# Routed tiles of a mixture of experts add their weighted results to the rows in memory, and the last stage copies

## The diff under test

The spare rows and their zeros are added to x2 (128 rows behind the 4,096). The window stage also keeps each slot's weight and the row that it adds to; an empty slot's row is one of the spare ones. In the routed stage the weight enters y's scale, and in place of SyncE's store GpSimd issues an indirect DMA that adds y to the rows of x2, each behind the landing of the one before. The last stage copies x2's rows to the output, memory to memory, with eight DMAs on each of two queues.

```diff
@@ fused
+            for k in range(LB):
+                sp.dma_start(x2_dram[s["TOKENS"]:s["TOKENS"] + P, k * P:(k + 1) * P], zero[:, 0:P]).then_inc(filled, 16)
@@ window
+            pool.iota(past[:, :], [[0, 1]], base=s["TOKENS"], channel_multiplier=1, allow_small_or_imprecise_dtypes=True)\
+                .then_inc(router.drawn, 1)
...
             dve.tensor_copy(slot_row[:, :], ps_r[0][:, 0:NT])
+            dve.tensor_scalar(empty, ps_r[0][:, P:P + NT], 0.0, None, ALU.is_equal).then_inc(emptied, 1)
+            dve.tensor_copy(slot_weight, ps_r[0][:, P:P + NT])
+            dve.wait_ge(emptied, 1)
+
+            dve.scalar_tensor_tensor(slot_sum, empty, past[:, :], ps_r[0][:, 0:NT], ALU.mult, ALU.max)
@@ routed_tiles
-        @block.sync
-        def _(sp):
-            def store(pair, u):
-                sp.wait_ge(y_done, no(pair, u) + 2)
-                pass_waits(sp, s)
-                sp.dma_start(y_dram[bass.ds((2 * pair + u) * P, P), :], y[:, u, :]).then_inc(stored[u], 16)
...
-            run_skewed(pool, tiles, [(0, gather)])
+            def add(pair, u):
+                n = no(pair, u)
+                pool.wait_ge(y_done, n + 2)
+                pass_waits(pool, s)
+                pool.tensor_copy(sum_at[:, u, :], slot_sum[:, bass.ds(2 * pair + u, 1)]).then_inc(sum_row_done, 1)
+                pool.wait_ge(sum_row_done, n)
+
+                if not isinstance(pair, int) or n > 1:
+                    pool.wait_ge(added, 16 * n - 16)
+                pass_waits(pool, s)
+                pool.indirect_dma_start(out=x2_dram[:, :], out_offset=bass.IndirectOffsetOnAxis(ap=sum_at[:, u, :], axis=0),
+                                        in_=y[:, u, :], in_offset=None, compute_op=ALU.add).then_inc(added, 16)
+
+            run_skewed(pool, tiles, [(0, gather), (4, add)], peeled=3)
+            pool.wait_ge(added, 16 * tiles)
...
-                act.wait_ge(stored[u], 16 * pair + 16)
+                if not isinstance(pair, int) or pair > 0:
+                    act.wait_ge(added, 16 * no(pair, u) - 32)
                 act.activation(y[:, u, :], ps_y[:, u, :], ACT.Copy, scale=yscale[:, u, :]).then_inc(y_done, 1)
...
-                dve.tensor_tensor(yscale[:, u, :], hinv[:, u, :],
-                                  scales[:, bass.ds(e, 1), 2:3].rearrange("p a k -> p (a k)"), ALU.mult)\
-                   .then_inc(yscale_done, 1)
+                dve.scalar_tensor_tensor(yscale[:, u, :], hinv[:, u, :],
+                                         scales[:, bass.ds(e, 1), 2:3].rearrange("p a k -> p (a k)"),
+                                         slot_weight[:, bass.ds(2 * pair + u, 1)], ALU.mult, ALU.mult).then_inc(yscale_done, 1)
@@ combine is replaced by put_out
+def put_out(nc, s, x2_dram, out):
+    B, CH, HD = s["B"], s["CH"], s["HD"]
+    by_batch = x2_dram[0:s["TOKENS"], :].rearrange("(m b j) l -> b m (j l)", b=B, j=HD)
     with ExitStack() as c:
+        put = [c.enter_context(nc.semaphore(f"put{k}")) for k in range(2)]
         block = c.enter_context(nc.Block())
 
         @block.sync
         def _(sp):
+            for b in range(0, B, 2):
+                sp.dma_start(out[b, :, :].rearrange("(m j) l -> m (j l)", j=HD), by_batch[b]).then_inc(put[0], 16)
+            sp.wait_ge(put[0], 16 * (B // 2))
+
+        @block.scalar
+        def _(act):
+            for b in range(1, B, 2):
+                act.dma_start(out[b, :, :].rearrange("(m j) l -> m (j l)", j=HD), by_batch[b]).then_inc(put[1], 16)
+            act.wait_ge(put[1], 16 * (B // 2))
```

More of the change, by code:

```diff
@@ L690, in _ @@
             sp.dma_start(table[:, :].rearrange("(p n) a -> p (n a)", p=P), zero[:, :]).then_inc(filled, 16)
+            for k in range(LB):
+                sp.dma_start(x2_dram[s["TOKENS"]:s["TOKENS"] + P, k * P:(k + 1) * P], zero[:, 0:P]).then_inc(filled, 16)
             run_skewed(sp, H, [(6, store_x2), (7, store_xn), (8, store_xT), (LAG + 2, store_tile), (0, load_c), (3, load_again),
                                (LAG + 1, load_rows), (0, load_x), (LAG, load_tile), (1, load_kernel)], peeled=5)
-            sp.wait_ge(filled, 16)
+            sp.wait_ge(filled, 16 * (LB + 1))
             for u in range(2):
@@ L1051, in window @@
 def window(nc, s, first, tiles, shared_parts, shared_scales, ident, xT_dram, x2_dram, table, logits, slots, tops, pairs,
-           tile_expert, slot_row, routed_w):
+           tile_expert, slot_row, slot_weight, slot_sum, empty, routed_w):
     LB, F, L, FB, TILES, E, NT = (s[k] for k in ("LB", "F", "L", "FB", "TILES", "E", "SORTED_TILES"))
@@ L1072, in window @@
         h_turned, h_hi_done, hT_done, down_done, y_done = (sem(n) for n in ("h_turned", "h_hi", "hT", "down", "y"))
+        past = sb("past", [P, 1])
+        emptied = sem("emptied")
         cleared, placed, sent, table_loaded, table_turned = (
@@ L1127, in _ @@
                 .then_inc(router.drawn, 1)
-            pool.wait_ge(router.drawn, 8)
+            pool.iota(past[:, :], [[0, 1]], base=s["TOKENS"], channel_multiplier=1, allow_small_or_imprecise_dtypes=True)\
+                .then_inc(router.drawn, 1)
+            pool.wait_ge(router.drawn, 9)
             todo = [(k, t) for t in range(TILES) for k in range(2)]
@@ L1242, in keep_pairs @@
             def keep_pairs():
-                dve.wait_ge(router.drawn, 8)
+                dve.wait_ge(router.drawn, 9)
                 for k in range(2):
@@ L1272, in _, with routed_tiles @@
             dve.tensor_copy(slot_row[:, :], ps_r[0][:, 0:NT])
-def routed_tiles(nc, s, pairs, weights, scales, ident, xn_dram, slot_row, y_dram, tile_expert):
+            dve.tensor_scalar(empty, ps_r[0][:, P:P + NT], 0.0, None, ALU.is_equal).then_inc(emptied, 1)
+            dve.tensor_copy(slot_weight, ps_r[0][:, P:P + NT])
+            dve.wait_ge(emptied, 1)
+            dve.scalar_tensor_tensor(slot_sum, empty, past[:, :], ps_r[0][:, 0:NT], ALU.mult, ALU.max)
+def routed_tiles(nc, s, pairs, weights, scales, ident, xn_dram, slot_row, slot_weight, slot_sum, x2_dram, tile_expert):
     LB, F, L, FB, E = (s[k] for k in ("LB", "F", "L", "FB", "E"))
@@ L1288, in routed_tiles @@
         x = sb("x", [P, 2, L])
-        row_at = sb("row_at", [P, 2, 1], U32)
+        row_at, sum_at = sb("row_at", [P, 2, 1], U32), sb("sum_at", [P, 2, 1], U32)
         xT = sb("xT", [P, 2, 2, LB, P], F16)
@@ L1299, in routed_tiles @@
         ps_y = psum("ps_y", [P, 2, 512])
-        loaded, stored = [sem(f"loaded{u}") for u in range(2)], [sem(f"stored{u}") for u in range(2)]
+        loaded = [sem(f"loaded{u}") for u in range(2)]
+        added, sum_row_done = sem("added"), sem("sum_row_done")
         x_turned, xT_hi_done, xT_done = sem("x_turned"), sem("xT_hi_done"), sem("xT_done")
@@ L1433, in _ @@
             act.sem_inc(y_done, 2)
-            run_skewed(act, tiles, [(0, high_x), (2, keep_hT), (1, swish), (1, high), (2, result)])
+            run_skewed(act, tiles, [(0, high_x), (2, keep_hT), (1, swish), (1, high), (2, result)], peeled=2)
         @block.vector
@@ L1475, in _ @@
             run_skewed(dve, tiles, [(0, low_x), (1, hidden), (1, low)])
-def combine(nc, s, x2_dram, y_dram, slots, tops, out):
-    L, TILES, HD = s["L"], s["TILES"], s["HD"]
+def put_out(nc, s, x2_dram, out):
+    B, CH, HD = s["B"], s["CH"], s["HD"]
+    by_batch = x2_dram[0:s["TOKENS"], :].rearrange("(m b j) l -> b m (j l)", b=B, j=HD)
     with ExitStack() as c:
[L1484 to L1490, removed]
+        put = [c.enter_context(nc.semaphore(f"put{k}")) for k in range(2)]
         block = c.enter_context(nc.Block())
@@ L1543, in build @@
     kpad = nc.dram_tensor("kpad", [2, H, P + L], F32)
-    x2_dram = nc.dram_tensor("x2_rows", [s["TOKENS"], L], F32)
+    x2_dram = nc.dram_tensor("x2_rows", [s["TOKENS"] + P, L], F32)
     xn_dram = nc.dram_tensor("xn_rows", [s["TOKENS"], L], F32)
@@ L1547, in build @@
     table = nc.dram_tensor("slot_table", [s["SORTED_TILES"] * P, 2], F32)
-    y_dram = nc.dram_tensor("y_sorted", [s["SORTED_TILES"] * P, L], F32)
     whole = (s["FB"] - 1) * P
@@ L1566, in build @@
         ident = identity(nc, s, c)
-        tops = sb("tops", [P, 2, TILES])
-        slots = sb("slots", [P, 2, TILES], U32)
-        pairs = sb("pairs", [P, 2, TILES, 2])
+        kept = sb("kept", [P, 8 * TILES])
+        tops = kept[:, 0:2 * TILES].rearrange("p (k t) -> p k t", k=2)
+        slots = kept[:, 2 * TILES:4 * TILES].bitcast(U32).rearrange("p (k t) -> p k t", k=2)
+        pairs = kept[:, 4 * TILES:8 * TILES].rearrange("p (k t a) -> p k t a", k=2, a=2)
+        slot_weight = kept[:, 0:s["SORTED_TILES"]]
+        empty = kept[:, s["SORTED_TILES"]:2 * s["SORTED_TILES"]]
+        slot_sum = kept[:, 2 * s["SORTED_TILES"]:3 * s["SORTED_TILES"]].bitcast(U32)
         slot_row = sb("slot_row", [P, s["SORTED_TILES"]], U32)
@@ L1587, in build @@
                 window(nc, s, s["FUSED_TILES"], TILES - s["FUSED_TILES"], shared_parts, shared_scales, ident, xT_dram, x2_dram,
```

(7 more changed lines are left out.)

## The computation

```python
x = x + long_convolution_attention(ctx, ctx, layernorm(x), ssm_kernel, D, 8)      # the rows x2
h = layernorm(x)                                                                   # the rows xn
scores = softmax(h @ gate_w); topk_w, topk_idx = top_k(scores, 2)                  # 8 experts, 2 for each token
g = silu(einsum('td,edh->teh', h, w_gate)) * einsum('td,edh->teh', h, w_up)        # h = 352
routed = einsum('teh,ehd,te->td', g, w_down, comb)                                 # comb: topk_w at topk_idx
shared = silu(h @ sw_gate) * (h @ sw_up) @ sw_down
x = x + (routed + shared)
```

## The kernel as it stood

| | before |
|---|---|
| time, median of 3 runs | 1488.57 us (1488.0 to 1491.4) |
| profiled execution, its own time | 1491.16 us |
| its span | 1489.4 us |
| TensorE busy | 1214.1 us (82%) |
| VectorE busy | 863.7 us (58%) |
| GpSimd busy | 668.8 us (45%) |
| ScalarE busy | 553.5 us (37%) |
| mean granted TensorE clock | 0.927 |
| memory read, written | 124.54 MB, 61.12 MB |

### Its profile

How to read it: one execution, slowest core, us unless ns; L and a number is a source line. 1 busy time by engine, 2 the same in 40 slices (tenths; PEclk the granted TensorE clock), 3 DMA queues, 4 the chain that set the end, 5 groups by cost and what they waited for, 6 DMA issues and landing times. The chain is left out here.

```text
span 1489.4 us, 28946 instructions
## 1 busy us (share of the span) xinstructions
PE 1214.1 (82%) x8222; PEld 913.3 (61%) x8223; DVE 863.7 (58%) x1869; ACT 553.5 (37%) x928; POOL 668.8 (45%) x679
## 2 busy tenths in 40 slices
PE   0363699999999999879877786999999999999300
PEld 0353689889988988646655554666666666666100
DVE  1374688888888888427655562444444444444355
ACT  2232355445445444113232221344444444444100
POOL 1355877777777777100466520222222222221475
PEclk9886899999999999999998898999999999999755
DMA  4242355455465453322544441222222222222599
GB/s 112 75 110 69 86 170 156 138 171 152 139 172 158 141 167 115 107 95 67 125 140 127 119 132 56 71 82 81 85 85 85 85 85 85 82 81 77 187 380 357
DMA packets 96843, 186.25 MB, mean 125 GB/s; under 512 B 13315, under 2 KB 21649, under 8 KB 96800
## 3 DMA queue, kind: packets, MB, share of 16 engines
q1 hardware_dynamic: 82640, 145.58, 32.1%
q0 software_dynamic: 14160, 40.13, 8.5%
HBM read 124.54 MB, written 61.12 MB: 125 GB/s over the span
## 5 line engine op out<-in xcount | busy, mean ns | idle before, releaser
L1357 PE MATMUL e_ps_gu<-gu_hi,e_xT 128*128 x1152 | 283.0, 315 | 0.0
L804 PE MATMUL a_ps_y<-a_kv_hi,a_toep_hi 128*128 128x288 f32 x640 | 205.4, 321 | 55.4 <-issue 48.5
L745 POOL TENSOR_TENSOR a_halves<-a_prods 128x512 f32<-128x512 f32 x128 | 163.2, 1287 | 71.3 <-DVE a_quarters L1007 47.0
L804 PE MATMUL a_ps_y<-a_kv_lo,a_toep_hi 128*128 128x288 f32 x640 | 194.1, 303 | 0.0
L804 PE MATMUL a_ps_y<-a_kv_hi,a_toep_lo 128*128 128x288 f32 x640 | 193.6, 302 | 0.0
L733 POOL TENSOR_TENSOR a_kv_lo<-a_kv,a_kv_hi 128x2304 fp32r<-128x2304 f32 x32 | 166.3, 5196 | 46.1 <-ACT a_kv_hi L886 36.7
L1357 PE MATMUL e_ps_gu<-gu_lo,e_xT 128*128 x576 | 181.1, 314 | 0.0
L1332 POOL COPY e_row_at<-slot_row 128x1 uint32 x72 | 26.8, 372 | 315.2 <-PE e_ps_x L1349 285.4
L804 PEld LDWEIGHTS a_ps_y<-a_kv_hi,a_toep_hi 128*128 128x128 f32 x640 | 125.9, 197 | 59.1 <-issue 57.7
L1357 PEld LDWEIGHTS e_ps_gu<-gu_hi,e_xT 128*128 128x128 f16 x1152 | 113.2, 98 | 53.3 <-issue 0.4
L1449 DVE SCALAR_TENSOR_TENSOR e_hid<-e_ps_gu,scales,e_gated 128x352 f32<-128x352 f32 x72 | 42.0, 583 | 173.6 <-PE e_ps_gu L1357 173.6
(11 more groups left out here) (200 smaller groups left out, 2906.6 us busy)
## 6 DMA issues: line engine op xcount, KB each, us to landing
y_sorted<-e_y SPq DMA_DIRECT2D x72, 256.0 KB, 2.0
a_c_in<-in_ctx SPq DMA_DIRECT2D x32, 256.0 KB, 4.0
a_x_in<-in_x SPq DMA_DIRECT2D x32, 256.0 KB, 4.1
a_toep_hi<-kpad SPq DMA_DIRECT2D x32, 256.0 KB, 3.6
a_toep_lo<-kpad SPq DMA_DIRECT2D x32, 256.0 KB, 4.3
a_x_again<-in_x SPq DMA_DIRECT2D x32, 256.0 KB, 3.5
x_rows<-a_x SPq DMA_DIRECT2D x32, 256.0 KB, 4.2
xn_rows<-a_xn SPq DMA_DIRECT2D x32, 256.0 KB, 4.2
```

The costliest lines, as they stand in the source:

```text
L745: pool.tensor_tensor(halves[:, lb, :, :].rearrange("p s (b j) -> p s b j", j=HD), pr[:, 0:FULL], pr[:, FULL:HD], ALU.add).then_inc(halves_ ...
L804: mm = pe.matmul(out, w[:, u, t], m[:, u, r, :].rearrange("p b n -> p (b n)"), start=(ib == 0 and k == 0), stop=(ib == lb and k == 2))
L1357: mm = pe.matmul(out, xT[:, u, a, kb, :], b[:, bass.ds(e, 1), kb, k * F:(k + 1) * F].rearrange("p a f -> p (a f)"), start=(kb == 0 and n = ...
```

## On the chip

Faster: a run takes 3.9% less time than it did.

| | before | after |
|---|---|---|
| time, median of 4 runs | 1489.99 us | 1430.58 us (1428.99 to 1438.87) |
| ratio to before | 1 | 0.9607, 95% interval 0.9562 to 0.9652 |
| profiled execution, span | 1489.4 us | 1428.8 us |
| first y, last y evicted (start) | 946.53, 1391.46 us | 942.31, 1387.17 us |
| last y to the end of the span | 97.9 us | 41.6 us |

The kernel became 59.4 us faster. The two traces split the 60.6 us between the spans with one landmark, ScalarE's eviction of the first and the last y. From first to last y pass 444.9 us in either kernel (1391.46 - 946.53 and 1387.17 - 942.31). Behind the last y lie 97.9 us before and 41.6 us after: 56.3 us.

A forecast was written before the change was run, and what follows sets the result against it. The prediction took TensorE to bound the routed stage and the DMA engines the old combining stage. From TensorE's end at 1393, the copy starts near 1404; 30 us plus 3 us to land give 1437, with some loss 1441 us; range 1422 to 1495.

The forecast's parts named there:

- Accumulations hide behind TensorE: Routed stage: one-at-a-time adds have a whole step of 6.21 us to land, so TensorE should keep its pace.
- each further microsecond of an add would cost 72 us: Routed stage, strongest way to the other side: adds above 6.2 us set the pace; 7.3 us gives 1520 us; slower 0.21.
- issued two steps ahead of its use: Routed stage: the gather, though delayed behind the add, is issued two steps ahead, so TensorE should keep its pace.
- The old tail was limited by the DMA engines: Old combining stage, about 96 us: limited by the DMA engines, share 1.04 at 400 GB/s, so 33.5 MB take 84 us.
- The copy in 30 us, and 3 us to land: New last stage: 8.4 MB memory to memory, 30 us taken between 21 and 42 us, plus 3 us to land.
- 11 us from TensorE's end to the copy: New tail, 1393 to near 1404: eviction about 2 us, index copy with hand-over 1.15, accumulation 5, stage change about 3.
- The estimate of 5 us for an add: New tail: the last accumulation takes 5 us, estimated from the gather's 3.3 us with one more read of the target.
- TensorE's end was put at 1393: End of the routed stage: TensorE, with nothing idle before its end, stops near 1393 us.
- some loss in the routed stage: Routed stage: an allowance that raised the forecast from 1437 to 1441 us.
- the seam: Between routed stage and copy: from TensorE's end at 1393 us to the copy's start near 1404, 11 us.

## Review

### Why the prediction held, and the step that failed

The cause of the gain is the end of the kernel. Behind the last routed result the old kernel spent 97.9 us combining, and the new one spends 41.6 us, so 56.3 us of the 59.4 us measured (1489.99 to 1430.58 us) come from there. The old end gathered two results for every token, weighed them, reloaded the shared rows and stored the sums; the new end only lets the last add land and copies 8.4 MB in 29.6 us. The time was forecast 10.4 us too long (1441 us), and one step of the reasoning, what limited the old end, was half wrong.

**Accumulations hide behind TensorE.** The prediction held that the adds, though made one at a time, would land within a routed step, so that TensorE keeps its pace. They land in 4.9 us and the stage takes 444.9 us from its first result to its last, with or without them; with the plain store put back in the changed kernel it takes 444.8 us. This was right, and closer than the prediction thought: in a kernel that made each add twice the chain was saturated and ran at about 5.6 us an add, and a step lasts 6.3 us. So the slack was 0.7 us a step. Beyond it, by the same sum, each further microsecond of an add would cost 72 us, and about 0.8 us more would have used up the whole gain. That the step held is shown; that it had so little room was not foreseen. The gather was thought to be issued two steps ahead of its use; it is 7.5 us ahead, little more than one step, and lands in 3.7 us. By the Trainium skill, "DMA: Bandwidth & Descriptors", Rules for kernel authors, an accumulating DMA must wait for the semaphore of the earlier DMA on the same bytes, since the read and the later write are not held together. The chain of waits follows that rule; no run here took the wait away.

**The old tail was limited by the DMA engines.** This step was half wrong: the tail had two limits of nearly one length, the bytes and GpSimd's issue of 64 gathers. The DMA engines moved 400 GB/s at a share of 1.04, and the chain of waits named GpSimd's gathers. With the bytes of the stage cut from 33.5 to 19.9 MB alone, the old kernel did not change (ratio 1.0005, tail 99.2 us): the gathers alone, one every 1.35 us, hold it. With the gathers replaced by plain loads that GpSimd need not issue, it gained 0.5% (tail 92.0 us): the bytes alone, at 402 GB/s, hold it nearly as long. With both, the tail fell to 60.9 us and the time by 2.5%. The change took away both at once, and VectorE's passes, which come next, too. The forecast did not suffer from the mistake, since its sum builds the new end from its own terms and never uses what limited the old one. That is luck of this edit: a forecast by the same step for the cut in bytes alone would have been a tail of about 62 us, 37 us too short.

**The copy in 30 us, and 3 us to land.** It took 29.6 us in all, so this term was 3.4 us too large. Memory at both ends did not halve the 400 GB/s of the old tail, but did lower it: the whole ran at 284 GB/s, and with half of the batches left out the copy was 13 us shorter, which is 323 GB/s at the margin.

**11 us from TensorE's end to the copy.** From the start of the last eviction, which TensorE's end sets free, to the first copy it was 12.0 us. The parts differ more than the sum: 0.9 us to the index copy (about 2 forecast), 2.0 us from there to the add (1.15; the wait for the add before it, 1.8 us, was not in the sum), 4.7 us for the add to land (5), and 4.4 us to change stage (3). With the plain store in the add's place the copy starts 3.2 us behind the last eviction. The estimate of 5 us for an add, made from the gather's 3.3 us, met 4.9 us in the loop. By the Trainium skill, "DMA: Bandwidth & Descriptors", Anatomy of one DMA, a DMA issued by GpSimd takes about 2.0 us and bytes over 436 GB/s, an estimate of 2.6 us for these 256 KB; the traces have 3.7 us for the gather and 4.9 us for the add, and they decide.

**What the 1441 us had too much.** The sum is one of positions, so it stands against the 1428.8 us of the span, 12.2 us less. TensorE's end was put at 1393; in the old kernel its last product ended at 1391.4 (the row that was read, 189.34 us busy from 1200 us on without a rest, even gives 1389.3), and in the new one at 1387.2. So 5.8 us are there: 1.6 us of reading, and 4.2 us because the routed stage began earlier. 4 us stood for some loss in the routed stage, which did not come. The copy was 3.4 us too large, and the seam 1.0 us too small.

**The few microseconds ahead of the routed stage.** The forecast had nothing for them, and their cause is open. In single traces the start of the routed stage scatters: one and the same code ahead of it, in the changed kernel and in the one that copies half, gave the first y at 942.3 and 954.4 us. So 4.2 us between two traces say little. The medians, each against the kernel before that ran beside it, say more. In the three kernels with the old code ahead of the routed stage, time and tail changed alike to within 0.2 us (fewer bytes 1.5 and 1.3 us longer, plain loads 5.9 and 5.9 us shorter, both together 36.8 and 37.0 us shorter). In the three with the new code the time fell by more than the tail did: 59.4 against 56.3 us, 70.2 against 63.7 us with the plain store, and 74.7 against 69.1 us with half the copy. These 3 to 6 us look like a gain ahead of the routed stage, where the first y came at 945.3 and 946.7 us with the new code and at 954.6 and 956.7 us with the old on one chip. No run changed that part alone, so it is not shown what brings it.

### What to carry to other kernels

When a stage shows an engine chained end to end and the DMA engines full at the same time, it may have two limits, and cutting either alone buys next to nothing (0 and 5.9 us here, 37 us for both): multiply out both (issues times interval, bytes over rate) and look for the third before promising a gain. Here work moved from the tail into a stage where TensorE is the limit at no cost, because the one serial chain that it forms there fits in a step and the DMA engines had room; price such a chain by the distance of two starts when it is saturated (5.6 us) and not by the time to landing (4.9 us). What is left of the move shows at the seam, where nothing hides the last link (7.4 us of tail here).

### What the runs showed of the hardware

An accumulating indirect DMA of 128 rows of 2 KB to memory takes GpSimd 1.59 us to issue (a gather 1.00 us) and 4.9 us to land (a gather 3.7 us beside the adds, 3.3 us without them), and in a chain one follows the other every 5.6 us. In the old kernel's last stage with fewer bytes to move, GpSimd issued gathers one every 1.25 us at best and every 1.35 us on average. An add also keeps the DMA engines busy longer than a gather for the same bytes, as the profile counts them. Queue rows of the DMA view, before (900 to 1410 us) and after (900 to 1390 us):

```profile
q0 software_dynamic: 6416, 21.04, 14.0%
q1 hardware_dynamic: 12225, 22.27, 11.9%
```

```profile
q0 software_dynamic: 15984, 37.50, 43.8%
q1 hardware_dynamic: 720, 1.31, 0.7%
```

Before, 84 gathers took 14.0% of 510 us, 0.85 us of all sixteen engines each. After, 72 gathers and 71 adds took 43.8% of 490 us, 214.6 us; less 61 us for the gathers, if they cost what they did before, that leaves an estimate of 2.2 us an add, two and a half times a gather. Of a step's 6.3 us that is a third of the DMA engines' time; there was room for it here, where their share had been 0.25. What a stage with fuller engines would do was not tried.

A copy from memory to memory in runs of 16 KB, on two queues, moved 284 GB/s with its start and 323 GB/s at the margin, against the 402 GB/s that plain loads and stores between memory and the on-chip buffer reached together.
